# Softmax numerators of a graph attention turned by DMA instead of by TensorE

## The edit

The subtracted scores are no longer transposed on TensorE. ScalarE takes both exponentials straight from SBUF, 1024 columns in a call, with the query on the partitions (`p_nat`); the remainder is formed in that layout, and two DMA transposes for each graph, one for the high and one for the low part, put them into `pT`, with a semaphore for each graph of a group. Eight of the 40 ring tiles of a step go. Both score pairs, the masks and two of the row maxima now belong to the projections' part of the step, so they are made a step earlier than the rest of the attention; the second layer norm and the store belong to a part of their own, a step later. The order of the other work in the step changes with this.

```diff
-TILES = ["skip", "a0", "a1", "xt0", "a2", "xt1", "pt00", "pt01", "a3", "q0", "pt10", "pt11", "q1", "k0", "pt20",
-         "c0", "ht", "pt21", "k1", "pr0", "pr1", "pt30", "pr2", "pt31", "o20", "c1", "c2", "c3", "pr3", "ct0", "s0",
-         "s1", "ct1", "o21", "y0", "y1", "px0", "px1", "v0", "v1"]
+TILES = ["a0", "a1", "xt0", "xt1", "a2", "a3", "q0", "q1", "k0", "ht", "k1", "c0", "pr0", "pr1", "pr2", "pr3", "c1",
+         "o20", "o21", "c2", "c3", "s0", "s1", "ct0", "ct1", "px0", "y0", "y1", "v0", "px1", "v1", "skip"]
...
-        p_full = sb("p_full", [128, G, HEADS, C])
+        p_nat = sb("p_nat", [128, 2, G, HEADS, C], F16)
...
+            def turn_high(j, g):
+                sp.wait_ge(p_hi, G * j + g + 1)
+                sp.sem_inc(turns_begun, 1)
+                sp.dma_start_transpose(pT[0][:, g, :, :], p_nat[:, 0, g, :, :].rearrange("p h c -> p (h c)")
+                                       ).then_inc(p_turned[g], 16)
+
+            def turn_low(j, g):
+                sp.wait_ge(p_lo, G * j + g + 1)
+                sp.sem_inc(turns_begun, 1)
+                sp.dma_start_transpose(pT[1][:, g, :, :], p_nat[:, 1, g, :, :].rearrange("p h c -> p (h c)")
+                                       ).then_inc(p_turned[g], 16)
...
+            with sp.Fori(3, GROUPS - 2) as n:
+                turn_high(n - 2, 0)
+                load_mask(n - 1)
+                turn_low(n - 2, 0)
+                turn_high(n - 2, 1)
+                turn_low(n - 2, 1)
+                turn_high(n - 2, 2)
+                turn_high(n - 2, 3)
                 load_adj(n + 2)
-                load_mask(n - 1)
+                turn_low(n - 2, 2)
+                turn_low(n - 2, 3)
                 load_x(n + 2)
-                store(n - 2)
+                store(n - 3)
...
-            def scores_transposed(s, j, g, t):
-                tile = f"pt{g}{t}"
-                bank = claim(s, tile)
-                pe.wait_ge(sub_ready, G * j + g + 1)
-                for h in range(QT):
-                    last = nc.tensor.transpose(bank[:, h * C:(h + 1) * C], sm[:, g, h, t, :], ident[:])
-                last.then_inc(bank_full[s.bank(tile)], 1)
...
             def context(s, j, g):
-                pe.wait_ge(p_lo, G * j + g + 1)
+                pe.wait_ge(p_turned[g], 32 * j + 32)
...
-            def exponential(s, j, g, t):
-                bank = filled(s, f"pt{g}{t}")
-                nc.scalar.activation(pT[0][:, g, t * QT:(t + 1) * QT, :].rearrange("p h c -> p (h c)"), bank[:],
-                                     ACT.Exp, bias=p_bias[:])
-            def exponential_full(s, j, g, t):
-                bank = ring[s.bank(f"pt{g}{t}")]
-                nc.scalar.activation(p_full[:, g, t * QT:(t + 1) * QT, :].rearrange("p h c -> p (h c)"), bank[:],
-                                     ACT.Exp, bias=p_bias[:]).then_inc(p_all, 1)
+            def exponential(j, g):
+                act.wait_ge(sub_ready, G * j + g + 1)
+                if later(j):
+                    act.wait_ge(cx_ready, G * j - G + g + 1)
+                nc.scalar.activation(p_nat[:, 0, g, :, :].rearrange("p h c -> p (h c)"),
+                                     sm[:, g, :, :, :].rearrange("p h t c -> p (h t c)"), ACT.Exp,
+                                     bias=p_bias[:]).then_inc(p_hi, 1)
+            def exponential_full(j, g):
+                act.wait_ge(p_hi, G * j + g + 1)
+                rows = sm[:, g, :, :, :].rearrange("p h t c -> p (h t c)")
+                nc.scalar.activation(rows, rows, ACT.Exp, bias=p_bias[:]).then_inc(p_all, 1)
...
             def exponentials_low(j, g):
-                P.tensor_tensor(pT[1][:, g, :, :], p_full[:, g, :, :], pT[0][:, g, :, :], ALU.subtract).then_inc(p_lo, 1)
+                pool.wait_ge(p_all, G * j + g + 1)
+                P.tensor_tensor(p_nat[:, 1, g, :, :].rearrange("p h c -> p (h c)"),
+                                sm[:, g, :, :, :].rearrange("p h t c -> p (h t c)"),
+                                p_nat[:, 0, g, :, :].rearrange("p h c -> p (h c)"), ALU.subtract).then_inc(p_lo, 1)
```

More of the change, by code:

```diff
@@ L207, in gnn_kernel @@
         proj_scaled, proj_hi, proj_ready = sem("proj_scaled"), sem("proj_hi"), sem("proj_ready")
-        p_all, p_lo, v_hi = sem("p_all"), sem("p_lo"), sem("v_hi")
+        p_hi, p_all, p_lo, v_hi = sem("p_hi"), sem("p_all"), sem("p_lo"), sem("v_hi")
+        p_turned = [sem(f"p_turned{g}") for g in range(G)]
+        turns_begun = sem("turns_begun")
         x_loaded, adj_loaded, mask_loaded, stored = sem("x_loaded"), sem("adj_loaded"), sem("mask_loaded"), sem("stored")
@@ L250, in sections, with section @@
             tiles, last = 0, []
-            def section(front, back, proj, attn):
+            def section(front, back, proj, attn, done):
                 nonlocal tiles, last
-                s = Section(front, back, proj, attn, tiles // RING, tiles % RING, last)
+                s = Section(front, back, proj, attn, done, tiles // RING, tiles % RING, last)
                 tiles, last = tiles + len(s.tiles), s.order[-RING:]
                 return s
[L258 to L261, removed]
+            emit(section(0, None, None, None, None))
+            emit(section(1, 0, None, None, None))
+            emit(section(2, 1, 0, None, None))
+            emit(section(3, 2, 1, 0, None))
+            steps, uses = GROUPS - 4, len(TILES) // RING
             assert len(TILES) % RING == 0 and [tile for tile, _ in last] == TILES[-RING:]
-            with eng.Fori(2, GROUPS - 1) as n:
-                last = Section(n, n - 1, n - 2, n - 3, 0, 0, []).order[-RING:]
-                emit(Section(n + 1, n, n - 1, n - 2, (n - 2) * uses + tiles // RING, tiles % RING, last))
+            with eng.Fori(3, GROUPS - 1) as n:
+                last = Section(n, n - 1, n - 2, n - 3, None, 0, 0, []).order[-RING:]
+                emit(Section(n + 1, n, n - 1, n - 2, n - 3, (n - 3) * uses + tiles // RING, tiles % RING, last))
             tiles += steps * len(TILES)
[L268 to L271, removed]
+            last = Section(GROUPS - 1, GROUPS - 2, GROUPS - 3, GROUPS - 4, None, 0, 0, []).order[-RING:]
+            emit(section(None, GROUPS - 1, GROUPS - 2, GROUPS - 3, GROUPS - 4))
+            emit(section(None, None, GROUPS - 1, GROUPS - 2, GROUPS - 3))
+            emit_last(section(None, None, None, GROUPS - 1, GROUPS - 2))
         block = ctx.enter_context(nc.Block())
@@ L315, in _ @@
             load_x(3)
-            with sp.Fori(2, GROUPS - 2) as n:
+            turn_high(0, 0)
+            load_mask(1)
+            turn_low(0, 0)
+            turn_high(0, 1)
+            turn_low(0, 1)
+            turn_high(0, 2)
+            turn_high(0, 3)
+            load_adj(4)
+            turn_low(0, 2)
+            turn_low(0, 3)
+            load_x(4)
+            with sp.Fori(3, GROUPS - 2) as n:
[6 more added lines that the diff above has]
+                turn_high(n - 2, 3)
@@ L317, in _ @@
                 load_adj(n + 2)
-                load_mask(n - 1)
+                turn_low(n - 2, 2)
+                turn_low(n - 2, 3)
                 load_x(n + 2)
-                store(n - 2)
+                store(n - 3)
+            turn_high(GROUPS - 4, 0)
             load_mask(GROUPS - 3)
-            store(GROUPS - 4)
-            load_mask(GROUPS - 2)
+            turn_low(GROUPS - 4, 0)
+            turn_high(GROUPS - 4, 1)
+            turn_low(GROUPS - 4, 1)
+            turn_high(GROUPS - 4, 2)
@@ new lines, in _ @@
+            turn_high(GROUPS - 4, 3)
+            turn_low(GROUPS - 4, 2)
+            turn_low(GROUPS - 4, 3)
+            store(GROUPS - 5)
+            turn_high(GROUPS - 3, 0)
+            load_mask(GROUPS - 2)
+            turn_low(GROUPS - 3, 0)
+            turn_high(GROUPS - 3, 1)
+            turn_low(GROUPS - 3, 1)
+            turn_high(GROUPS - 3, 2)
+            turn_high(GROUPS - 3, 3)
+            turn_low(GROUPS - 3, 2)
+            turn_low(GROUPS - 3, 3)
+            store(GROUPS - 4)
@@ L324, in _ @@
+            turn_high(GROUPS - 2, 0)
+            load_mask(GROUPS - 1)
+            turn_low(GROUPS - 2, 0)
+            turn_high(GROUPS - 2, 1)
+            turn_low(GROUPS - 2, 1)
+            turn_high(GROUPS - 2, 2)
+            turn_high(GROUPS - 2, 3)
+            turn_low(GROUPS - 2, 2)
+            turn_low(GROUPS - 2, 3)
             store(GROUPS - 3)
-            load_mask(GROUPS - 1)
+            turn_high(GROUPS - 1, 0)
+            turn_low(GROUPS - 1, 0)
+            turn_high(GROUPS - 1, 1)
@@ L326, in _ @@
+            turn_low(GROUPS - 1, 1)
             store(GROUPS - 2)
+            turn_high(GROUPS - 1, 2)
+            turn_low(GROUPS - 1, 2)
+            turn_high(GROUPS - 1, 3)
+            turn_low(GROUPS - 1, 3)
             store(GROUPS - 1)
@@ L342, in _ @@
                 released[f"c{g}"] = lambda i, g=g: (cx_ready, G * i + g + 1)
-                for t in range(DT):
```

(185 more changed lines are left out.)

94 lines of the change are left out of this document (29 added, 65 removed).

## The program it belongs to

```python
# x: [128, 128, 256], adj: [128, 128, 128]
x = layernorm(x + L0(x, adj))              # hypergraph convolutions, 256 -> 512 -> 256
q, k, v = proj(x, Wq), proj(x, Wk), proj(x, Wv)          # 8 heads of 32
scores = einsum('bhqd,bhkd->bhqk', q, k) * 32 ** -0.5
attn = softmax(scores * (adj + adj)[:, None], axis=-1)
ctx = einsum('bhqk,bhkd->bhqd', attn, v)
x = layernorm(x + (ctx @ Wo.T + bo))
```

## The kernel as it stood

| | before |
|---|---|
| median of three runs | 1376.62 us (1376.28 to 1379.2) |
| profiled execution: time, span | 1379.9 us, 1378.0 us |
| TensorE matmul busy | 1323.5 us (96%), 13207 instructions |
| TensorE weight load busy | 1199.2 us (87%) |
| VectorE busy | 1109.3 us (80%) |
| GpSimd busy | 989.8 us (72%) |
| ScalarE busy | 896.3 us (65%) |
| DMA moved | 53.30 MB, mean 39 GB/s |

### One profiled run, no edit

How to read it: one execution, slowest core, us unless ns; L and a number is a source line. 1 busy time by engine, 2 the same in 40 slices (tenths; PEclk the granted TensorE clock), 3 DMA queues, 4 the chain that set the end, 5 groups by cost and what they waited for, 6 DMA issues and landing times.

```text
span 1378.0 us, 37442 instructions
## 1 busy us (share of the span) xinstructions
PE 1323.5 (96%) x13207; PEld 1199.2 (87%) x13207; DVE 1109.3 (80%) x2652; ACT 896.3 (65%) x1734; POOL 989.8 (72%) x753
## 2 busy tenths in 40 slices
PE   6699999999999999999999999999999999999965
PEld 5699998989999898999988899989899998989854
DVE  5688888888888888888888888888888888898745
ACT  3366667776666776666777666677666667766543
POOL 3567777777787777777787777777777878777542
PEclk9899999999999999999999999999999999999976
DMA  4001111110110110110011010011111001110000
GB/s 133 22 24 47 30 32 44 46 45 31 46 30 30 46 46 30 46 46 31 30 46 46 30 46 30 30 46 46 39 37 46 30 30 46 46 38 15 24 9 31
DMA packets 70020, 53.30 MB, mean 39 GB/s; under 512 B 2288, under 2 KB 69488, under 8 KB 70000
## 3 DMA queue, kind: packets, MB, share of 16 engines
q1 hardware_dynamic: 70000, 53.03, 12.0%
HBM read 36.25 MB, written 16.78 MB: 38 GB/s over the span
## 4 chain that ended last, share of the span: by engine, by line
PE 94%; DVE 2%; issue 1%; POOL 1%; ACT 1%; DMA 1%; SPq 0%; ACTq 0%; POOLq 0%; DVEq 0%
PE ring L371 54%; PE ring L440 9%; PE ring L504 8%; PE ring L514 6%; PE scores L495 5%; PE ring L422 4%; PE ring L523 3%; PE ring L460 2%; PE ring L406 2%; PE ring L397 1%; POOL sm L1290 1%; DMA p_full<-in_w1t 1%; DVE sm L1036 0%; DVE mx L1043 0%; POOL z_rstd L1226 0%
## 5 line engine op out<-in xcount | busy, mean ns | idle before, releaser
L1290 POOL TENSOR_TENSOR sm<-sm,mx 128x1024 f32<-128x1024 f32 x128 | 244.1, 1908 | 153.0 <-DVE mx L1043 153.0
L1296 POOL TENSOR_TENSOR p_lo<-p_full,p_hi 128x1024 f16<-128x1024 f32 x124 | 265.3, 2151 | 14.0 <-ACT p_full L709 14.0
L703 ACT ACTIVATE p_hi<-ring,p_bias 128x512 f16<-128x512 f32 x256 | 175.3, 698 | 7.3 <-PE ring L504 7.3
L709 ACT ACTIVATE p_full<-ring,p_bias 128x512 f32<-128x512 f32 x256 | 177.6, 710 | 0.0
L643 ACT ACTIVATE px_hi<-ring 128x512 fp32r<-128x512 f32 x64 | 38.3, 598 | 201.1 <-PE ring L422 201.1
L943 DVE TENSOR_TENSOR pr_lo<-ring,pr_hi 128x512 fp32r<-128x512 f32 x128 | 88.4, 691 | 90.9 <-ACT pr_hi L643 85.0
L1036 DVE TENSOR_TENSOR sm<-scores,adj_mask 128x1024 f32<-128x1024 f32 x128 | 155.1, 1218 | 0.0
L1043 DVE TENSOR_REDUCE mx<-sm 128x8 f32<-128x1024 f32 x128 | 154.8, 1211 | 0.0
L504 PE MATMUL ring<-ident,sm 128*128 128x128 f32 x1024 | 146.3, 277 | 5.2 <-POOL sm L1290 5.2
L643 ACT ACTIVATE pr_hi<-ring 128x512 fp32r<-128x512 f32 x128 | 77.3, 605 | 107.2 <-PE ring L440 107.2
L1226 POOL TENSOR_TENSOR z_rstd<-z_var,neg_half 128x2 f32<-128x2 f32 (+1 forms) x96 | 77.8, 810 | 89.3 <-DVE z_var L988 71.7
(11 more groups left out here) (150 smaller groups left out, 3912.3 us busy)
## 6 DMA issues: line engine op xcount, KB each, us to landing
x_in<-in_x SPq DMA_DIRECT2D x32, 512.0 KB, 3.5
out_dram<-y_out SPq DMA_DIRECT2D x32, 512.0 KB, 2.9
adj_in<-in_adj SPq DMA_DIRECT2D x32, 256.0 KB, 2.9
adj_mask<-in_adj SPq DMA_DIRECT2D x32, 256.0 KB, 3.1
p_full<-in_w_proj SPq DMA_DIRECT2D x1, 1024.0 KB, 11.4
p_full<-in_w1t SPq DMA_DIRECT2D x1, 512.0 KB, 8.0
p_full<-in_w2t SPq DMA_DIRECT2D x1, 512.0 KB, 8.9
b_rows<-in_b SPq DMA_DIRECT2D x1, 256.0 KB, 5.3
```

Source lines behind the costliest of these rows:

```text
L703: nc.scalar.activation(pT[0][:, g, t * QT:(t + 1) * QT, :].rearrange("p h c -> p (h c)"), bank[:], ACT.Exp, bias=p_bias[:])
L709: nc.scalar.activation(p_full[:, g, t * QT:(t + 1) * QT, :].rearrange("p h c -> p (h c)"), bank[:], ACT.Exp, bias=p_bias[:]).then_inc(p_al ...
L1290: P.tensor_tensor(sm[:, g, :, :, :], sm[:, g, :, :, :], mx[:, g, :, :].unsqueeze(3).broadcast_to([128, QT, DT, C]), ALU.subtract).then_inc ...
L1296: P.tensor_tensor(pT[1][:, g, :, :], p_full[:, g, :, :], pT[0][:, g, :, :], ALU.subtract).then_inc(p_lo, 1)
```

## Timing with the edit

Change in run time: -7.9%.

| | before | changed |
|---|---|---|
| median of four runs | 1377.22 us (1376.28 to 1379.2) | 1268.5 us (1268.02 to 1268.55) |
| span of the profiled execution | 1378.0 us | 1265.9 us |
| TensorE matmul busy | 1323.5 us, 13207 instructions | 1197.4 us, 12183 instructions |
| VectorE, GpSimd, ScalarE busy | 1109.3, 989.8, 896.3 us | 1102.4, 986.6, 843.7 us |
| DMA moved | 53.30 MB | 120.50 MB |

The ratio is 0.9208, with a 95% interval of 0.9192 to 0.9224: the kernel takes 7.9% less time.

A forecast was written before the change was run, and what follows sets the result against it. The prediction took TensorE as the bound, busy 40.96 of 41 us and still above VectorE after the change. 1377 us less 110 for the transposes gave 1267, plus 8 of new waits 1275 us, range 1240 to 1340.

The forecast's parts named there:

- The term of the sum: TensorE's 32 transposes a group, taken at their 8% of the chain that ended last: 110 us, or 3.4 us a group, saved.
- ScalarE: Two exponentials of 512 columns (698 and 710 ns) become one call of 1024, saving a little; ScalarE is not on the path.
- The DMA transposes hidden behind other work: DMA queue: eight turns a group, 1.8 to 2.9 us each, 14 to 23 us of a 37 us step, hidden before the context products.
- The other side of the forecast: DMA queue: each turn holds it for 6 us, eight need 48 us a group, about 1617 us in all; slower 0.19.
- New waits of 8 us: Some 8 us added because VectorE is at 34 of 37 us and the ring has fewer tiles between filling and reuse.
- the bare sum of 1267 us: Whole kernel: 1377 us less 110 us for the transposes taken off TensorE, before any new waits are added.

## Afterwards

### Why the prediction was right

**The main cause.** TensorE was busy throughout the step before and after the change, and 32 transposes of a group went from it to the DMA queue: a step fell from 40.56 to 36.70 us. With 32 transposes a group put back on TensorE as dead work, and nothing else touched, the changed kernel took 1371.05 us instead of 1268.5; 93% of the gain was gone. The freed time did not become a gain by itself: with the transposes left out of the old kernel, nothing in their place and its order kept but for two places on ScalarE, it took 1378.35 us against 1378.19 before, no gain at all.

**The term of the sum.** The forecast took the transposes' share of the chain that ended last (8%, 110 us or 3.4 us a group) and not their busy time of 146.3 us, because neighbouring matmuls overlap. Measured were 3.86 us a step, and 3.5 us for the dead transposes: the chain's share was the better measure, the busy time would have said 4.6. Where the further 0.3 to 0.4 us a step come from was not tried. That the sum of 110 us came out so near is in part luck: it is 3.4 us over 32 groups, and the step's 3.86 us are saved in the 29 steps in which the pipeline is full, which makes 112.

**ScalarE.** Forecast: a little saved, off the path. An exponential of 1024 columns took 1.15 us against 1.41 for two halves, busy time fell from 896 to 844 us, and ScalarE holds 1% of the chain that ended last.

**The DMA transposes hidden behind other work.** The forecast said that these turns stay hidden, since hidden-layer, query and key tiles stand between the exponentials and the first context product. Right, but closer than it said, and so in part luck. It put a turn at 1.8 to 2.9 us by plain loads; a turn landed in 3.1 to 3.3 us, of which 1.23 us are the issue. Eight issues fill 10 us of a 36.7 us step, as a queue far from its limit should; yet the first turned tile lands only some 0.7 us before TensorE takes it. With four more turns in a step, each ahead of a needed one, the kernel took 1354.0 us and lost three quarters of the gain (ratio 0.9813 against 0.9208). The other side of the forecast, a turn that holds the queue for 6 us and a kernel of 1617 us, had its direction right and its price wrong: a turn did move fewer bytes per microsecond of the DMA engines than the plain transfers of the kernel before (185 against 321 GB/s), but held the queue for 1.23 us.

**New waits of 8 us.** The forecast added them for VectorE's load and the shorter ring. There were none: TensorE idled 0.00 us in the stretch from 300 to 1000 us, and the time came 6.5 us under the forecast, next to the bare sum of 1267 us.

**What the forecast left out.** It counted the freed TensorE time as gain whatever the order of the step, and gave the move of masks, score pair, layer norm and store no part in it. Taking either part of the move back cost time. With the second layer norm and the store back at the end of the attention's step the kernel took 1319.67 us: VectorE's last tile of the step came late, behind the output's statistics, and the next hidden-layer product waited for it (21.1 us of 700). With the masks and score pairs back in the attention's step it took 1497.86 us, in a single run. TensorE waited 70.1 us of 700, 43.9 of them for the incidence tile that VectorE makes and the propagator that ScalarE scales, and only 2.6 before the context products, which need the turns; its granted clock also fell to 0.50, the lower of its two levels, after 2 us in which it was busy for 0.38, and its own work took 3.1 us a step longer. As I placed those tiles myself, the two times show that the places matter and do not price the moves. The new order by itself, with the transposes kept on TensorE, does not shorten TensorE's work (40.5 us a group) and took 1476.18 us; where the tiles stood in that kernel was my choice, so its time does not price the order. In the old kernel the transposes had been covering for waits: TensorE was busy in all of the step, but once they were left out it idled 2.9 us a step, 1.4 of them for the scaled propagator behind ScalarE's exponentials and 1.1 before the context products, where GpSimd's last remainder came late. This the busy share could not show. In that test ScalarE made all of the third graph's exponentials ahead of the scaled propagator, where the old kernel made half of them and the changed kernel makes none. What the old order gives with that graph's exponentials behind the scaled propagator was not tried, so which of the moves were needed stays open.

### What to carry to other kernels

When the bounding engine is relieved of work, ask who delivers the inputs of what it does next: the gain is the work taken off it only as far as the others are ready that much sooner, and a step in which all is busy tells nothing of that. Leaving the work out without a replacement is a cheap test of it; here it gave nothing, and so showed that the old order, as it stood in that test, could not use the freed time. For overlapped matmuls, a group's share of the chain was here a better price than its busy time. Read the room of a hidden transfer from the two times in the trace, landing and use, rather than from the share of the queue.

### What the runs showed of the hardware

A DMA transpose of 128 x 1024 fp16 from SBUF to SBUF held the issuing queue for 1.23 us, where a plain load of 256 KB held it for 0.38 us, and landed in 3.1 to 3.3 us. It went as small packets. The queue's packets, megabytes and share of the 16 DMA engines are, before, after, and with each low part turned twice:

```profile
q1 hardware_dynamic: 70000, 53.03, 12.0%
```

```profile
q1 hardware_dynamic: 340336, 120.18, 41.7%
```

```profile
q1 hardware_dynamic: 475504, 153.75, 52.4%
```

The packets rose by 1056 for each of the 256 turns, so one is some 250 bytes. The engines' time is (0.417 x 1265.9 - 0.12 x 1378) / 256 = 1.4 us of all 16 for 256 KB, about 185 GB/s; the 128 further turns of the third line give 1.4 us again. The plain transfers of the kernel before moved 53.03 MB in 0.12 x 1378 = 165 us of all engines, or 321 GB/s. The Trainium skill, page "Advanced Engine Details and Errata", section "X-Bar Transpose (TRN2)", says that transposing DMAs are as fast as regular ones and expects 350 to 400 GB/s; these runs show about half of that. Against the plain transfers here, which all go from or to HBM, it is 0.58 of the rate.
